# Layer 2's edge part run beside the last dense pass, its rows parked and put in place at the head of layer 3

## The chip, the cores and the metric

The kernel runs on one core of one Trainium2 chip. A core has five engines with a queue of instructions each: TensorE (PE, matrix products and transposes), VectorE (DVE), ScalarE (ACT), GpSimd (POOL, which here issues the indirect transfers that gather and scatter single rows) and SyncE (SP, which issues the plain transfers). Sixteen DMA engines carry the transfers. Each engine takes its instructions strictly in order and waits on semaphores that the others count up.

The metric is the device time of one launch in microseconds. Before the change it is 2868.36 (median of 3 runs, 2865.36 to 2872.12).

## The reference

A graph of 50000 nodes with rows of 128 features, 12500 edges, four layers, each followed by a residual and a layer norm:

```
x = _layernorm(x + L0(x, edge_attr, src, dst))   # relu([x | sum of x[src] | sum of edge_attr] @ W.T + b)
x = _layernorm(x + L1(x, (src, dst)))            # 8-head attention, batch norm over the nodes, relu, + x
x = _layernorm(x + L2(x, (src, dst)))
x = _layernorm(x + L3(x, edge_attr, weight, src, dst))

# layer 2 (here its dst is edge_index[0] = src of the graph)
h = features @ W_neigh.T + b_neigh
h_src = h[src]
edge_feats = abs(h[dst] - h_src)
new_h = concatenate([h_src, edge_feats]) @ W_edge.T + b_edge
seg_sum = segment_sum(new_h, dst); cnt = segment_sum(1, dst)
s = (h + seg_sum) / maximum(cnt, 1)
z = concatenate([features, s]) @ W_lin.T + b_lin

# layer 3: a product over the edges that end at a node; a node without edges has the product 1
node_h = segment_prod(h[src] * edge_feat * bf * cut, dst)
out = softplus(node_h @ W3 + b3) - log 2
```

Only a node at which an edge starts or ends needs the edge sums. For all the others a layer is a dense function of the node's own row. The kernel uses this: dense passes over all 50000 rows, and edge stages that recompute the rows with edges and overwrite them.

## The kernel before

Nodes go in 98 groups of 512 rows (97 whole ones, then 336 rows), four tiles of 128. Edges, padded to 98 tiles of 128, go in 25 groups of four tiles (the last has two). The stages follow each other, each in a block of its own that all engines enter and leave together:

- `sort_edges` sorts the edges by end and by start on PE and DVE and leaves the row numbers for gathers and scatters, and for each edge a flag that says whether the edge before it belongs to the same node (`joined`).
- the edge rows of layers 0 and 3 (`edge_rows_stage`) beside the dense pass of layer 0 (`dense_stage`, "d0").
- the edge parts of layers 0 and 1, the statistics of the batch norm.
- "d1": `dense_stage` for layer 1, beside `compose_stage`, which folds weights together for layers 2 and 3. Then `layer1_ends`, which overwrites the rows with edges: 98 scatters.
- "d2": `last_dense_stage`, layers 2 and 3 for nodes without edges in one pass. It writes to `last` a row of 256: the output of layer 2 and, beside it, that of layer 3.
- "e2": `layer2_ends`. For each edge group POOL gathers two times four tiles of rows from `x2` (L1966); PE turns them (L1997), forms the neighbour projections (L2007 to L2013), the edge matrix (L2022) and the outcome (L2031 to L2037); DVE scans counts and sums along the sorted edges (L2097, L2103) and measures two norms; POOL scatters the finished rows of 256 into `last` (L1978).
- "e3": `layer3_ends`. POOL gathers rows from `last` (L2206), so it has to see what e2 wrote; then products, norm, scatter (L2217).

e2 and e3 run alone. The edge part of e2 reads `x2` and writes `last`, d2 reads `x2` and writes all of `last`, so e2's scatters have to come after d2's stores.

What sets the order where two stages run beside each other is `run_stages`. It hands both stages' parts to `both_groups`, which writes out for every engine the same sequence of steps: a step takes one edge group and four node groups, in four sub-steps; in each sub-step first the edge parts that are booked for it, then the node parts of one node group. A part's lag says how many groups behind the newest it works. Nothing is reordered later; an engine that waits for a node part holds up the edge part behind it, and the other way round.

In a dense pass a node group goes: SP load (256 KB), PE turn (four transposes), ACT copy out of PSUM, PE project (bias and four products), then norm and store. In d0 and d1 DVE adds the residual (L1000), measures (L590, L598) and scales the four tiles (L614), ACT makes the inverse deviation with Ln and Exp (L604, L607). In d2 ACT squares and sums each of four tiles twice (L1115, L1126), with a square root; DVE takes reciprocals, scales (L1159, L1185) and adds (L1169). Because the row that layer 3 adds is one and the same for all nodes without edges, d2 needs no product for it.

Of the kernel before, what the change touches and what calls it, by code (L numbers as in the profile page):

```python
# [279 lines left out]
def sort_edges(nc, c, sh, t, o_end, o_start):  # L280
# [6 lines left out]
    with stage(nc) as (ctx, semaphore):  # L287
# [16 lines left out]
        joined = sb("joined", [128, 2, 128], BF16)  # L304
        banks = [ctx.enter_context(nc.psum_tensor(f"so_bank{k}", [128, 512], F32)) for k in range(2)]
# [4 lines left out]
        joined_stored, joined_in = sem("joined_stored"), sem("joined_in")  # L310

# [11 lines left out]
        with nc.Block() as block:  # L323
# [15 lines left out]
            def _(pe):  # L339
# [19 lines left out]
                last.then_inc(columns_turned, 1)  # L359

            @block.vector
            def _(dve):
# [110 lines left out]
                link(dve.tensor_scalar(o_start["other_at"][:, :], banks[1][:, 0:et], last_node, None, ALU.min))  # L473
# [413 lines left out]
def dense_stage(nc, ctx, semaphore, c, sh, tag, src, dst, weight, bias_m, eps, gram=None):  # L887
# [33 lines left out]
    def sync(sp):  # L921
# [14 lines left out]
        return [(0, load), (6, store)], finish  # L936
# [39 lines left out]
    def scalar(act):  # L976
# [9 lines left out]

        def finish():
            if gram is not None:
                act.wait_ge(gram_added, groups)
                act.activation(gram[:, :], gram_ps[:, 0:129], ACT.Copy).then_inc(x_t_out, 1)  # L990
        return [(0, copy), (3, deviation)], finish

    def vector(dve):
# [3 lines left out]
        def add(g, k, r, size):  # L997
            p, t = size
            dve.wait_ge(sum_made, g + 1)
            dve.scalar_tensor_tensor(flat(u[0:p, k % 4, 0:t, :]), summed[k % banks][0:p, 0:t * 128], 0.0,  # L1000
                                     flat(x[0:p, k, 0:t, :]), ALU.max, ALU.add).then_inc(u_made, 1)
# [8 lines left out]

        def scale(g, k, r, size):
# [9 lines left out]
        return [(2, add), (2, stats), (4, scale), (2, moments)], None  # L1021
    return {"sync": sync, "tensor": tensor, "scalar": scalar, "vector": vector}


def last_dense_stage(nc, ctx, semaphore, c, sh, w, src, table):
# [9 lines left out]
    def sem(name):  # L1035
# [7 lines left out]
    squares = sb("squares", [128, 2, NT, 128])  # L1043
    power, dev, inv, power2, dev2, inv2 = (sb(k, [128, 4, NT]) for k in ("power", "dev", "inv", "power2", "dev2", "inv2"))
    turned, summed, row_ps = [ps("turned0"), ps("turned1")], [ps(f"summed{k}") for k in range(4)], ps("row")
    x_in, stored = ([sem(f"{name}{k}") for k in range(LOADS)] for name in ("x_in", "stored"))
    (row_made, x_turned, x_t_out, sum_made, power_made, dev_made, inv_made, y_made, u2_made, power2_made, dev2_made,
     inv2_made, y2_made) = (sem(k) for k in (
         "row_made", "x_turned", "x_t_out", "sum_made", "power_made", "dev_made", "inv_made", "y_made", "u2_made",
         "power2_made", "dev2_made", "inv2_made", "y2_made"))  # L1050
# [22 lines left out]
    def tensor(pe):  # L1073
        pe.matmul(row_ps[:, :], c["onesb"][:, :], flat(w["lone_mc"][:, :, :]), start=True, stop=True) \
            .then_inc(row_made, 1)

        def turn(g, k, r, size):
            p, t = size
            pe.wait_ge(x_in[k], r * 16 + 16)
            if reused(g):  # L1080
                pe.wait_ge(x_t_out, g - 1)
            for j in range(t):
                last = pe.transpose(turned[k % 2][:, j * 128:j * 128 + p], x[0:p, k, j, :], c["ident"][0:p, 0:p])  # L1083
# [16 lines left out]
    def scalar(act):  # L1100
        def copy(g, k, r, size):
# [4 lines left out]
            act.activation(view(x_t[:, k % 2, :], p, t), view(turned[k % 2], p, t), ACT.Copy).then_inc(x_t_out, 1)  # L1106

        def measure(g, k, r, size):
            p, t = size
            s = k % 4  # L1110
            act.wait_ge(sum_made, g + 1)
            if reused(g, 1):
                act.wait_ge(power_made, g)
            for j in range(t):
                last = act.activation(squares[0:p, 0, j, :], summed[s][0:p, j * 128:(j + 1) * 128], ACT.Square,  # L1115
                                      accum_out=power[0:p, s, j:j + 1])
            last.then_inc(power_made, 1)

        def measure2(g, k, r, size):
            p, t = size  # L1120
            s = k % 4
            act.wait_ge(u2_made, g + 1)
            if reused(g, 1):
                act.wait_ge(power2_made, g)
            for j in range(t):
                last = act.activation(squares[0:p, 1, j, :], u2[0:p, s, j, :], ACT.Square,  # L1126
                                      accum_out=power2[0:p, s, j:j + 1])
            last.then_inc(power2_made, 1)

        def deviation(g, k, r, size):  # L1130
            p, t = size
            act.wait_ge(power_made, g + 1)
            act.activation(dev[0:p, k % 4, 0:t], power[0:p, k % 4, 0:t], ACT.Sqrt, bias=c["ln_eps"][0:p, :],
                           scale=1.0 / D).then_inc(dev_made, 1)

        def deviation2(g, k, r, size):
            p, t = size
            act.wait_ge(power2_made, g + 1)
            act.activation(dev2[0:p, k % 4, 0:t], power2[0:p, k % 4, 0:t], ACT.Sqrt, bias=c["ln_eps"][0:p, :],
                           scale=1.0 / D).then_inc(dev2_made, 1)  # L1140
        return [(2, measure), (0, copy), (2, deviation), (4, measure2), (4, deviation2)], None

    def vector(dve):
        dve.wait_ge(row_made, 1)

        def invert(g, k, r, size):
            p, t = size
            dve.wait_ge(dev_made, g + 1)
            dve.reciprocal(inv[0:p, k % 4, 0:t], dev[0:p, k % 4, 0:t]).then_inc(inv_made, 1)

        def scale(g, k, r, size):
            p, t = size
            s = k % 4
            if reused(g, 4):
                dve.wait_ge(stored[(k + 4) % LOADS], (r * 16 if k < 4 else r * 16 + 16))
                dve.wait_ge(u2_made, g - 3)
            dve.wait_ge(inv_made, g + 1)
            for j in range(t):
                last = dve.tensor_scalar(y[0:p, s, j, :], summed[s][0:p, j * 128:(j + 1) * 128],  # L1159
                                         inv[0:p, s, j:j + 1], None, ALU.mult)  # L1160
            last.then_inc(y_made, 1)

        def add(g, k, r, size):
            p, t = size
            s = k % 4
            dve.wait_ge(y_made, g + 1)
            if reused(g, 4):
                dve.wait_ge(y2_made, g - 3)
            dve.tensor_tensor(u2[0:p, s, 0:t, :], row_ps[0:p, 0:t * 128].rearrange("p (t f) -> p t f", f=D),  # L1169
                              y[0:p, s, 0:t, :], ALU.add) \  # L1170
                .then_inc(u2_made, 1)

        def invert2(g, k, r, size):
            p, t = size
            dve.wait_ge(dev2_made, g + 1)
            dve.reciprocal(inv2[0:p, k % 4, 0:t], dev2[0:p, k % 4, 0:t]).then_inc(inv2_made, 1)

# [9 lines left out]
        return [(3, invert), (5, invert2), (3, scale), (5, scale2), (3, add)], None  # L1187
# [3 lines left out]
def order_buffers(nc, ctx, sh, tag):  # L1191
# [6 lines left out]
    o["kept"] = ctx.enter_context(nc.sbuf_tensor(f"{tag}_kept", [128, sh["et"]], F32))  # L1198
# [5 lines left out]


def joined_stage(nc, semaphore, sh, t, o):

    joined_in = semaphore("os_joined_in")
# [1224 lines left out]
```

## Time and profile before

| what | value |
|---|---|
| median of 3 runs | 2868.36 us (2865.36 to 2872.12) |
| the profiled execution | 2877.34 us, its span 2875.5 us |
| busy share of the span: PE, DVE, ACT, POOL | 51%, 68%, 39%, 48% |
| d1 to its last store, with compose | about 1240 to 1531 us |
| d2, from SP's first load to its end | 1677 to 2018 us |
| e2 | 2019 to 2462 us |
| e3 | 2462 to 2875.5 us |
| granted TensorE clock, mean of the span | 0.794 |

The shares are means over stages with different limits. In d1 DVE is the busy engine, in d2 ACT, in e2 and e3 POOL issues transfers most of the time and the rest waits on it and on each other. The granted clock is 1 where TensorE runs at 2.4 GHz and 0.5 where it runs at 1.2 GHz; a value between is a mean over both.

### The profile page before, as it was taken

The page shows a single profiled execution, that of the slowest core. Times are in us where ns is not written, and L with a number is a line of the kernel's source. Part 1 is how long each engine was busy: PE and PEld are TensorE (multiplying, and loading weights), DVE is VectorE, ACT ScalarE, POOL GpSimd, SP SyncE. Part 2 cuts the span into 40 slices and gives each one's busy share as a digit, 9 for nine tenths or more (in the row PEclk, how much of TensorE's full clock was granted, in tenths as well). Part 3 has the DMA queues.
Part 4 walks back from the last instruction along what each step waited for, and adds up shares of the span by engine and source line. Part 5 has one row for each costly group of instructions (what it writes and reads, how often), then busy time and mean ns, then how long its engine had stood idle before and what let it go on. Part 6 is the DMA issues. An engine that isn't in the chain of part 4 may idle for free. (4 is left out here: it accounts for less than half of the span.)

```text
span 2875.5 us, 36748 instructions
## 1 busy us (share of the span) xinstructions
PE 1473.8 (51%) x8184; PEld 1165.8 (41%) x8318; DVE 1959.0 (68%) x7012; ACT 1130.1 (39%) x3738; POOL 1370.5 (48%) x1281
## 2 busy tenths in 40 slices
PE   0188888856663656456662136554467665121121
PEld 0078777845651323245551135444234333111111
DVE  6588777856672999989996538888265557244443
ACT  0055555521112666633332249999232222011111
POOL 0044444447776787300004710000777775677776
PEclk9999998978886777779995568999787778555555
DMA  0267667655541111035553247776211111222211
GB/s 19 73 192 231 204 200 215 208 160 151 150 136 41 44 39 43 18 107 190 189 188 109 91 146 240 242 247 231 61 57 57 57 57 55 77 64 62 64 56 39
DMA packets 253808, 345.78 MB, mean 120 GB/s; under 512 B 34642, under 2 KB 163124, under 8 KB 253441
## 3 DMA queue, kind: packets, MB, share of 16 engines
q1 hardware_dynamic: 208224, 245.23, 26.1%
q0 software_dynamic: 45472, 99.40, 12.4%
q14 instruction: 82, 0.66, 0.1%
q8 instruction: 30, 0.49, 0.1%
HBM read 181.26 MB, written 166.88 MB: 121 GB/s over the span
## 5 line engine op out<-in xcount | busy, mean ns | idle before, releaser
L1966 POOL DMA_INDIRECT e_xa<-x,by_start_own_at x98 | 108.8, 1110 | 381.9 <-SPq L1953 352.4
L1840 POOL DMA_INDIRECT x<-e_y,by_end_store_at x98 | 96.5, 985 | 390.3 <-DVE e_y L614 364.4
L707 POOL DMA_INDIRECT p_xs<-x,p_other_i x98 | 100.6, 1027 | 357.0 <-issue 219.5
L614 DVE TENSOR_SCALAR d_y<-d_u,d_norm_moments,d_norm_inv 128x128 f32<-128x128 f32 (+1 forms) x782 | 215.9, 345 | 0.0
L982 ACT ACTIVATE d_x_t<-d_turned 128x512 f32<-128x512 f32 x196 | 116.7, 595 | 243.6 <-PE d_turned L951 243.6
L951 PE MATMUL d_turned<-ident,d_x 128*128 128x128 f32 (+1 forms) x782 | 129.5, 290 | 152.0 <-DMA d_x<-x 151.2
L2233 PE MATMUL e_turned<-ident,e_message 128*128 128x128 f32 x98 | 26.9, 429 | 334.1 <-DVE e_product L2303 289.0
L590 DVE BATCH_NORM_STATS2 d_norm_stats<-d_u 128x6 f32<-128x128 f32 (+1 forms) x782 | 170.6, 281 | 6.8
L951 PEld LDWEIGHTS d_turned<-ident,d_x 128*128 128x128 f32 (+1 forms) x782 | 90.8, 146 | 188.3 <-DMA d_x<-x 115.4
L614 DVE TENSOR_SCALAR e_y<-e_u,e_norm_moments,e_norm_inv 128x128 f32<-128x128 f32 x294 | 82.8, 361 | 121.9 <-ACT e_norm_inv L607 77.4
L2233 PEld LDWEIGHTS e_turned<-ident,e_message 128*128 128x128 f32 x98 | 17.5, 217 | 340.8 <-issue 247.5
L1000 DVE SCALAR_TENSOR_TENSOR d_u<-d_summed,d_x 128x512 f32<-128x512 f32 x196 | 131.4, 670 | 30.2 <-PE d_summed L963 30.1
L1491 POOL DMA_INDIRECT at_xa<-x,by_end_own_at x98 | 127.0, 1296 | 41.5 <-issue 29.6
L2259 ACT ACTIVATE e_size<-e_out_ps 128x512 f32<-128x512 f32 (+1 forms) x25 | 14.7, 588 | 328.7 <-PE e_out_ps L2245 328.7
L1083 PE MATMUL d_turned<-ident,d_x 128*128 128x128 f32 x391 | 69.3, 305 | 137.5 <-DMA d_x<-x 137.5
L1978 POOL DMA_INDIRECT last<-e_rows,by_start_store_at x98 | 110.8, 1130 | 49.1 <-issue 29.4
L1491 POOL DMA_INDIRECT at_xb<-x,by_end_other_at x98 | 114.5, 1169 | 29.9 <-issue 29.9
L2217 POOL DMA_INDIRECT last<-e_y,e_store x98 | 110.2, 1125 | 32.5 <-issue 31.9
L2103 DVE TENSOR_TENSOR_SCAN e_seg_sum<-by_start_joined,e_seg_sum,e_new_h 128x512 f32<-128x512 f32 (+2 forms) x24 | 30.3, 1261 | 139.8 <-ACT e_new_h L2078 139.7
L1283 POOL DMA_INDIRECT e_rows<-rows_d,by_end_idx_at x98 | 99.3, 1013 | 45.8 <-issue 44.6
L1966 POOL DMA_INDIRECT e_xb<-x,by_start_other_at x98 | 105.6, 1078 | 29.9 <-issue 28.7
L2206 POOL DMA_INDIRECT e_xa<-last,e_own x98 | 100.7, 1028 | 39.7 <-issue 29.5
(436 smaller groups left out, 5812.0 us busy)
## 6 DMA issues: line engine op xcount, KB each, us to landing
d_x<-x SPq DMA_DIRECT2D x291, 256.0 KB, 3.2
x<-d_y SPq DMA_DIRECT2D x194, 256.0 KB, 2.0
last<-d_both SPq DMA_DIRECT2D x97, 512.0 KB, 2.9
rows_d<-p_row SPq DMA_DIRECT2D x24, 776.0 KB, 4.8
p_dist_row<-weight_flat SPq DMA_DIRECT2D x24, 256.0 KB, 4.4
p_ea<-edge_attr SPq DMA_DIRECT2D x24, 256.0 KB, 3.0
factors<-e_rows SPq DMA_DIRECT2D x24, 256.0 KB, 2.4
x_ends<-e_y SPq DMA_DIRECT2D x24, 256.0 KB, 3.3
```

Source lines behind the costliest of these rows:

```text
L590: last = dve.bn_stats(nm["stats"][0:p, s, j, :], rows[:, j, :])
L614: last = dve.tensor_scalar(out[:, j, :], rows[:, j, :], nm["moments"][0:p, s, j, 0:1], nm["inv"][0:p, s, j:j + 1], ALU.subtract, ALU.mult)
L707: pool.indirect_dma_start(out=xs[:, k, j, :], out_offset=None, in_=t["x"], in_offset=bass.IndirectOffsetOnAxis(ap=other_i[:, g * GT + j:g ...
L951: last = pe.transpose(bank[:, j * 128:j * 128 + p], x[0:p, k, j, :], c["ident"][0:p, 0:p])
L982: act.activation(view(x_t[:, k % 2, :], p, t), view(turned[k % banks], p, t), ACT.Copy).then_inc(x_t_out, 1)
L1000: dve.scalar_tensor_tensor(flat(u[0:p, k % 4, 0:t, :]), summed[k % banks][0:p, 0:t * 128], 0.0, flat(x[0:p, k, 0:t, :]), ALU.max, ALU.add) ...
L1283: pool.indirect_dma_start(out=rows[:, k, j, :], out_offset=None, in_=t["rows_d"][0:sh["ep"], :], in_offset=bass.IndirectOffsetOnAxis(ap=o[ ...
L1491: pool.indirect_dma_start(out=to[:, k, j, :], out_offset=None, in_=t["x1"], in_offset=bass.IndirectOffsetOnAxis(ap=numbers[:, g * GT + j:g ...
L1966: pool.indirect_dma_start(out=to[:, k, j, :], out_offset=None, in_=t["x2"], in_offset=bass.IndirectOffsetOnAxis(ap=numbers[:, g * GT + j:g ...
L1978: pool.indirect_dma_start(out=t["last"], out_offset=bass.IndirectOffsetOnAxis(ap=o["store_at"][:, g * GT + j:g * GT + j + 1], axis=0), in_ ...
L2206: pool.indirect_dma_start(out=to[:, k, j, :], out_offset=None, in_=halves, in_offset=bass.IndirectOffsetOnAxis(ap=numbers[:, g * GT + j:g ...
L2217: pool.indirect_dma_start(out=halves, out_offset=bass.IndirectOffsetOnAxis(ap=store[:, g * GT + j:g * GT + j + 1], axis=0), in_=y[:, k, j, ...
```

## The change

- e2 is no longer a stage of its own. `layer2_stage` has the edge parts, and `run_stages` writes them beside those of `last_dense_stage`, one edge group to four node groups. It has half of PSUM's eight banks, d2 the other half: d2's turned banks go from two to one, its sums from four to two.
- The finished rows are not scattered. SP stores them in the order of the edges to a new table `rows_l2`. `layer3_ends` begins by loading them back in 25 pieces of 512 KB and scattering them into `last`, 98 scatters, and waits for all of these before its first gather.
- In e2, `W_neigh` is folded into `W_edge` and `W_lin` beforehand (`wne`, `wnl`, `b2ne`, `bnl` in `compose_stage`), so three products with 512 columns go and the outcome is in two banks, one of which ACT scales by the inverse count. The counts come from the sort (two scans, a carry, a reciprocal, four transposes more), so e2's count scan, its logarithm and exponential, the numerator and the mean go.
- d2's norms: ACT squares a group in one instruction, DVE sums by `tensor_reduce`, ACT makes the inverse by Ln and Exp and scales the four tiles straight out of PSUM; DVE keeps the sum with the constant row and the second scaling. `compose_stage` no longer spreads that row into three parts.
- d1: the scaling of the four tiles moves from DVE to ACT, with a small DVE instruction for the shift, and the store waits one group longer.

```diff
 def dense_stage(...)                       # d0 with gram, d1 without
+        def scale(g, k, r, size):          # ACT
...
+                last = act.activation(y[0:p, s, j, 0:128], u[0:p, s, j, :], ACT.Identity,
+                                      scale=norm["inv"][0:p, s, j:j + 1], bias=shift[0:p, s, j:j + 1])
-        return [(0, copy), (3, deviation)], finish
+        return [(0, copy), (3, deviation), *([] if gram is not None else [(5, scale)])], finish
...
-        return [(2, add), (2, stats), (4, scale), (2, moments)], None
+        return [(2, add), (2, stats), (4, scale if gram is not None else shift_by), (2, moments)], None

 def last_dense_stage(...)
-            bank = summed[k % 4]
+            bank = summed[k % 2]
             pe.wait_ge(x_t_out, g + 1)
-            if reused(g, 4):
-                pe.wait_ge(y_made, g - 3)
+            if reused(g):
+                pe.wait_ge(y_made, g - 1)
...
+        def scale(g, k, r, size):          # ACT
...
+                last = act.activation(y[0:p, s, j, :], summed[k % 2][0:p, j * 128:(j + 1) * 128], ACT.Copy,
+                                      scale=inv[0:p, s, j:j + 1])
...
-        return [(2, measure), (0, copy), (2, deviation), (4, measure2), (4, deviation2)], None
+        return [(5, inverse2), (2, square), (0, copy), (3, inverse), (3, scale), (4, square2)], None
...
-        return [(3, invert), (5, invert2), (3, scale), (5, scale2), (3, add)], None
+        return [(5, scale2), (2, reduce), (3, add), (4, reduce2)], None

+def layer2_stage(nc, ctx, semaphore, c, sh, t, w, o, joined):
+    def sync(sp):
...
+            sp.dma_start(edge_rows(t["rows_l2"], g, tiles), rows[:, k, 0:tiles, :]).then_inc(stored[k], 16)
...
+        return [(5, store, 0)], finish
...
+        return [(0, gather, 0)], None      # POOL
...
+        return [(1, gaps, 0), (0, turn_own, 0), (2, combine, 1), (0, turn_other, 2), (1, edge, 2)], None     # PE
...
+        return [(3, lambda ...: norm_inverse(norm, ...), 0), (0, copy_own, 1), (1, absolute, 1),              # ACT
+                (2, mean, 2), (4, lambda ...: norm_inverse(norm2, ...), 0), (0, copy_other, 3), (1, take, 3)], None
...
+        return [(2, aggregate, 0), (3, scale, 1), (4, scale2, 2), (3, measure2, 2), (2, measure, 3)], None   # DVE

 def layer3_ends(...)
+                def load_back(g, k, r, tiles):       # SP
+                    if reused(g, 4):
+                        sp.wait_ge(put[k], r * 16 * GT)
+                    sp.dma_start(back[:, k, 0:tiles, :], edge_rows(t["rows_l2"], g, tiles)).then_inc(back_in[k], 16)
+                edge_rings(sp, sh, (0, load_back))
...
+                def put_back(g, k, r, tiles):        # POOL
+                    pool.wait_ge(back_in[k], r * 16 + 16)
...
+                edge_rings(pool, sh, (0, put_back), unrolled=True)
+                for k in range(4):
+                    pool.wait_ge(put[k], 16 * slot_tiles(sh, k, 4))

 def program(...)
-            run_stages(nc, sh, joined_stage(nc, inner_semaphore, sh, t, o_start),
+            run_stages(nc, sh, layer2_stage(nc, inner, inner_semaphore, c, sh, t, w, o_start, o["joined"]),
                        last_dense_stage(nc, inner, inner_semaphore, c, sh, w, t["x2"], t["last"]))
-            layer2_ends(nc, c, sh, t, w, o_start)
```

How the instructions stand now. First TensorE: before, e2's steps stood in a stretch of their own, after all of d2. This is the piece of one edge group there from its last turn to the head of its outcome (turned, h, gap, own and out are PSUM banks):

```order
L1998 MATMUL e_turned_b<-ident,e_xb 128x128
L2007 MATMUL e_h_ps<-e_xb_t,w_w2n_t 128x512
L2008 MATMUL e_gap_ps<-e_xa_t,w_w2n_t 128x512
L2009 MATMUL e_gap_ps<-e_xb_t,w_w2n_neg 128x512
L2013 MATMUL e_own_ps<-e_xa_t,w_w2n_t 128x512
L2031 MATMUL e_out_ps<-w_b2l_m,onesb 128x512
```

And this is what TensorE has in the merged stage in the first sub-step of a step and the start of the second (`e_` are layer 2's tiles, `d_` those of the dense pass):

```order
L2041 MATMUL e_edge_ps<-e_xa_t,w_w2n_t 128x512
L2042 MATMUL e_edge_ps<-e_xb_t,w_w2n_neg 128x512
L2027 MATMUL e_turned<-ident,e_xa 128x128 x4
L1130 REGISTER_ALU
L1132 MATMUL d_turned<-ident,d_x 128x128 x4
L1141 MATMUL d_summed<-w_bz_mc,onesb 128x512
L1144 MATMUL d_summed<-w_wz,d_x_t 128x128 x4
L2056 MATMUL e_far_ps<-w_bnl_m,onesb 128x512
L2060 MATMUL e_far_ps<-w_wnl,e_xa_t 128x128
L2061 MATMUL e_far_ps<-w_w2l_b,e_seg_sum 128x128
```

The edge parts stand between one node group's project (L1144) and the next one's turn (L1132). The outcome (from L2056 on: a bias, eight products, a bias and four more) is the longest of them.

Second, ScalarE in d2. One node group before:

```order
L1106 ACTIVATE d_x_t<-d_turned 128x512
L1133 ACTIVATE d_dev<-d_power,ln_eps 128x4
L1126 ACTIVATE d_squares,d_power<-d_u 128x128 x4
L1139 ACTIVATE d_dev<-d_power,ln_eps 128x4
L1115 ACTIVATE d_squares,d_power<-d_summed 128x128 x4
```

And the last sub-step of a step in the merged stage, layer 2's copy and its new edge features first:

```order
L2090 ACTIVATE e_xb_t<-e_turned 128x512
L2104 ACTIVATE e_new_h<-e_edge_ps,w_b2ne 128x512
L1196 ACTIVATE d_log<-d_power,ln_eps 128x4
L1201 ACTIVATE d_inv<-d_log 128x4
L1162 ACTIVATE d_squares<-d_summed 128x512
L1155 ACTIVATE d_x_t<-d_turned 128x512
L1168 ACTIVATE d_log<-d_power,ln_eps 128x4
L1171 ACTIVATE d_inv<-d_log 128x4
L1181 ACTIVATE d_both<-d_summed,d_inv 128x128 x4
L1190 ACTIVATE d_squares<-d_u 128x512
```

Eight small squares became two whole ones, and the four scalings (L1181) now stand on ScalarE behind the copy (L1155) and the inverse (L1171).

Third, GpSimd between layers 2 and 3. Before:

```order
L1978 DMA last<-e_rows,by_start_store_at 50000x256 x26
L1953 UNCONDITIONAL_BRANCH
L73 ISA
L2192 UNCONDITIONAL_BRANCH
L2206 DMA e_xa<-last,e_own 128x128
L2206 DMA e_xb<-last,e_other 128x128
```

Now:

```order
L2015 DMA e_xb<-x,by_start_other_at 128x128
L178 UNCONDITIONAL_BRANCH
L73 ISA
L2217 UNCONDITIONAL_BRANCH
L2225 DMA last<-e_back,by_start_store_at 50000x256 x98
L2244 DMA e_xa<-last,e_own 128x128
L2244 DMA e_xb<-last,e_other 128x128
```

All 98 scatters now stand in a row behind the merged stage and ahead of layer 3's first gather; before, all but the last 26 stood between gathers of layer 2.

## Rows read from the trace of the kernel before

**Rows 1.** Windows by stage: us, PE, PEld, DVE, ACT, POOL busy (count), PEclk, DMA share, GB/s.

```profile
141.00:590.00 449.00, 374.71 (x2830) 352.80 (x2879) 348.70 (x1460) 248.73 (x562) 196.63 (x195) 0.95 0.68 210
1280.00:1500.00 220.00, 138.14 (x1008) 120.93 (x1027) 217.26 (x1028) 86.81 (x238) 0.00 (x0) 1.00 0.58 188
1541.00:1667.00 126.00, 24.00 (x86) 15.30 (x86) 70.19 (x297) 27.30 (x67) 96.18 (x98) 0.50 0.29 88
1760.00:2000.00 240.00, 132.18 (x954) 116.35 (x970) 203.96 (x822) 235.75 (x1416) 0.00 (x0) 0.99 0.72 245
2019.00:2462.00 443.00, 267.24 (x901) 151.06 (x914) 239.83 (x738) 119.77 (x276) 325.20 (x294) 0.76 0.18 55
```

**Rows 2.** Timeline, d2's first transfer and turn, e3's first gather: start, duration, [idle, releaser].

```profile
1677.48 0.34 SPq L1212 DMA_DIRECT2D by_start_joined<-joined_rows  x1
...
1689.62 1.76 PE L1083 MATMUL d_turned<-ident,d_x 128*128 128x128 f32 x7 [11.51 <-DMA d_x<-x]
...
2463.66 1.05 POOL L2206 DMA_INDIRECT e_xa<-last,e_own  x1 [10.15 <-DVE e_store L2276]
```

**Rows 3.** Timeline of d1, one period of the dense pass.

```profile
1505.02 0.66 DVE L1000 SCALAR_TENSOR_TENSOR d_u<-d_summed,d_x 128x512 f32<-128x512 f32 x1
1505.14 0.30 ACT L604 ACTIVATE d_norm_log<-d_norm_moments,ln_eps 128x4 f32<-128x4 f32 x1 [1.12 <-DVE d_norm_moments L598]
...
1505.47 0.21 ACT L607 ACTIVATE d_norm_inv<-d_norm_log 128x4 f32<-128x4 f32 x1
...
1507.81 0.66 DVE L1000 SCALAR_TENSOR_TENSOR d_u<-d_summed,d_x 128x512 f32<-128x512 f32 x1
```

**Rows 4.** Timeline of ACT: whole and small tiles, none, one and two pointer operands.

```profile
1533.26 1.52 ACT L1792 ACTIVATE e_active<-mixed,shift,scale 128x512 f32<-128x512 f32 x2
...
1851.30 0.33 ACT L1126 ACTIVATE d_squares<-d_u 128x128 f32<-128x128 f32 x1
1851.50 0.22 ACT L1126 ACTIVATION_READ_ACCUMULATOR d_squares<-d_u 128x1 f32 x1
...
1853.07 0.26 ACT L1115 ACTIVATE d_squares<-d_summed 128x128 f32<-128x128 f32 x1
1853.23 0.20 ACT L1115 ACTIVATION_READ_ACCUMULATOR d_squares<-d_summed 128x1 f32 x1
...
2228.72 0.59 ACT L2051 ACTIVATE e_xb_t<-e_turned_b 128x512 f32<-128x512 f32 x1
2229.20 0.69 ACT L2073 ACTIVATE e_h_other<-e_h_ps,w_b2n 128x512 f32<-128x512 f32 x1
```

**Rows 5.** Timeline of PE in the stage with d0, at the full clock.

```profile
348.02 0.38 PE L960 MATMUL d_summed<-w_b_m,onesb 128*128 128x512 bf16 x1
348.24 1.05 PE L963 MATMUL d_summed<-w_w0x,d_x_t 128*128 128x128 f32 x8
349.13 0.60 PE L951 MATMUL d_turned<-ident,d_x 128*128 128x128 f32 x4
...
352.71 1.02 PE L724 MATMUL p_act<-p_radial,w_l3w 128*128 128x512 f32 x2
353.57 0.60 PE L951 MATMUL d_turned<-ident,d_x 128*128 128x128 f32 x4
354.01 1.06 PE L971 MATMUL d_gram<-d_y 128*128 128x129 f32 x8
```

**Rows 6.** Timeline of PE in that stage, after a wait.

```profile
360.10 0.65 PE L951 MATMUL d_turned<-ident,d_x 128*128 128x128 f32 x4 [3.05 <-DMA d_x<-x]
...
362.37 1.92 PE L963 MATMUL d_summed<-w_w0x,d_x_t 128*128 128x128 f32 x8 [0.22 <-issue]
```

**Rows 7.** Timeline of DVE in d2; its scan by lines (count, busy, mean ns, idle, releaser).

```profile
1850.92 0.86 DVE L1185 TENSOR_SCALAR d_both<-d_u,d_inv 128x128 f32<-128x128 f32 x4
1851.70 0.68 DVE L1169 TENSOR_TENSOR d_u<-d_row,d_both 128x512 f32<-128x512 f32 x1
...
L2103 DVE TENSOR_TENSOR_SCAN e_seg_sum<-by_start_joined,e_seg_sum,e_new_h 128x512 f32<-128x512 f32 (+2 forms) x24 | 30.3, 1261 | 139.8 <-ACT e_new_h L2078 139.7
```

More of the change, by code:

```diff
@@ L935, in finish @@
                 sp.wait_ge(y_stored[k], 16 * len(range(k, groups, LOADS)))
-        return [(0, load), (6, store)], finish
+        return [(0, load), (6 if gram is not None else 7, store)], finish
     def tensor(pe):
@@ L985, in deviation @@
             norm_inverse(norm, act, g, k % 4, *size)
+        def scale(g, k, r, size):
+            p, t = size
+            s = k % 4
+            act.wait_ge(shift_made, g + 1)
+            if reused(g, 4):
+                act.wait_ge(y_stored[(k + 4) % LOADS], (r * 16 if k < 4 else r * 16 + 16))
+            for j in range(t):
+                last = act.activation(y[0:p, s, j, 0:128], u[0:p, s, j, :], ACT.Identity,
+                                      scale=norm["inv"][0:p, s, j:j + 1], bias=shift[0:p, s, j:j + 1])
+            last.then_inc(y_made, 1)
         def finish():
@@ L1105, in copy, with square @@
                 act.wait_ge(sum_made, g - 1)
-            act.activation(view(x_t[:, k % 2, :], p, t), view(turned[k % 2], p, t), ACT.Copy).then_inc(x_t_out, 1)
-        def measure(g, k, r, size):
+            act.activation(view(x_t[:, k % 2, :], p, t), view(turned, p, t), ACT.Copy).then_inc(x_t_out, 1)
+        def square(g, k, r, size):
             p, t = size
-            s = k % 4
             act.wait_ge(sum_made, g + 1)
[L1112 to L1130, printed above, removed]
+            if reused(g):
+                act.wait_ge(power_made, g - 1)
@@ L1131, in deviation, with inverse @@
+            act.activation(flat(squares[0:p, k % 2, 0:t, :]), summed[k % 2][0:p, 0:t * 128], ACT.Square) \
+                .then_inc(squared, 1)
+        def inverse(g, k, r, size):
             p, t = size
             act.wait_ge(power_made, g + 1)
[L1133 to L1140, printed above, removed]
@@ L1141, in scalar @@
-        return [(2, measure), (0, copy), (2, deviation), (4, measure2), (4, deviation2)], None
[L1143 to L1149, printed above, removed]
+            act.activation(log[0:p, k % 4, 0:t], power[0:p, k % 4, 0:t], ACT.Ln, bias=c["ln_eps"][0:p, :],
+                           scale=1.0 / D).then_inc(log_made, 1)
@@ L1151, in scale @@
+            act.wait_ge(log_made, g + 1)
+            act.activation(inv[0:p, k % 4, 0:t], log[0:p, k % 4, 0:t], ACT.Exp, scale=-0.5).then_inc(inv_made, 1)
         def scale(g, k, r, size):
@@ new lines, in inverse2 @@
+        def inverse2(g, k, r, size):
+            p, t = size
+            act.wait_ge(power2_made, g + 1)
+            act.activation(log2[0:p, k % 4, 0:t], power2[0:p, k % 4, 0:t], ACT.Ln, bias=c["ln_eps"][0:p, :],
+                           scale=1.0 / D).then_inc(log2_made, 1)
+            act.wait_ge(log2_made, g + 1)
+            if reused(g, 4):
+                act.wait_ge(y2_made, g - 3)
+            act.activation(inv2[0:p, k % 4, 0:t], log2[0:p, k % 4, 0:t], ACT.Exp, scale=-0.5).then_inc(inv2_made, 1)
@@ L2172, in layer3_ends @@
         own, other, store = (sb(k, [128, sh["et"]], I32) for k in ("own", "other", "store"))
-        doubled = sem("doubled")
+        doubled, joined_in = sem("doubled"), sem("joined_in")
+        back = sb("back", [128, 4, GT, 2 * D])
+        back_in, put = ([sem(f"{name}{k}") for k in range(4)] for name in ("back_in", "put"))
         gathered = [sem(f"gathered{k}") for k in range(4)]
```

540 lines of the change are left out of this document (279 added, 261 removed).

## The prediction

> **What bounds the kernel now.** I read the table of windows by stage first, since the means of the page mix stages with different limits. In d1 VectorE is busy 217 of 220 us and ScalarE 87; in d2 ScalarE is busy 236 of 240 and the DMA engines 0.72; in e2 none is: POOL 325 of 443 us, PE 267, DVE 240, ACT 120, DMA 0.18 [rows 1]. e2 costs 443/25 = 17.7 us an edge group, while d2 and e2 want different things. So the question is what one merged step (one edge group, four node groups) costs, and what the scatters that are put off cost at the head of layer 3. The block that the change replaces runs from d2's first transfer (1677.48) to layer 3's first gather (2463.66): 786.2 us [rows 2].
>
> **The merged step, at the full clock.** One round of the node parts in the new order: project of group i-1 waits for the scaling of i-3, which frees its bank; that scaling stands on ScalarE behind the copy of group i, which waits for the turn of i; and that turn stands on TensorE behind the project of i-2 and the edge part. So the round is a loop of PE and ACT in turn, and neither hides the other:
> - PE project: 348.02 to 349.13, 1.11; in it the bias 0.22 and four products 0.89, so 0.22 each [rows 5].
> - PE edge part E, below.
> - PE turn: 0.65, since it starts on an idle engine (360.10) [rows 6].
> - ACT copy: pitch 2228.72 to 2229.20, 0.48 [rows 4].
> - ACT inverse: Ln to Exp 0.33, Exp 0.21: 0.54 [rows 3].
> - ACT scaling, four small tiles from PSUM. Pitch 0.16 (1853.07 to 1853.23), a pointer adds 0.10 (0.69 against 0.59): 3 x 0.26 + 0.36 = 1.14 [rows 4].
> - three hand-overs between engines, some 0.02 each.
>
> Together 4.0 us + E. TensorE's edge parts: a 512-column product takes 0.86 (352.71 to 353.57), a turn 0.44 (353.57 to 354.01) [rows 5]. Sub-step 0: two products and a turn, 2.16. Sub-step 1: two biases, twelve small products, 0.44 + 12 x 0.2225 = 3.1. Sub-step 2: a turn and two products, 2.16. Sub-step 3: nothing, but there ScalarE is the longer one with two edge copies (0.48 + 0.58), two inverses (0.54 and 0.43), two squares, copy and scaling, 4.6. The step is 6.15 + 7.1 + 6.15 + 4.6 = 24.0 us.
>
> Does another engine need longer? DVE's node part per sub-step is 0.86 for the second scaling and three passes of 0.69 (the two `tensor_reduce` over 512 columns are not in the trace; 0.68 is the pass of the same size, and both bounds, 0.4 and 1.3, leave the sum below 24) [rows 7]: 11.7. Its edge part was 240/25 = 9.6 in e2 and loses the count scan (as long as the sum's, 1.26) and two passes: 7.0 [rows 1, 7]. Sum 18.7 of 24. POOL issues eight gathers: at 126/98 = 1.29 us (98 scatters with an idle POOL queue) 10.3 [rows 1]. DMA: d2 moved a node group in some 3.5 us (341 us for 98) at a share of 0.72, and a step adds 1 MB, 4 us at d2's 245 GB/s [rows 1]: 14. All hidden, and they lose their cover only below some 19 us.
>
> **The clock.** TensorE ran at 0.95 of 2.4 GHz in the stage with d0 (busy 375 of 449 us), at 0.99 in d2 (132 of 240) and at 0.76 in e2 (267 of 443, with long waits between bursts) [rows 1]. After a wait of 3.05 the projection took 1.92 instead of 1.05, the 1.2 GHz level [rows 5, 6]. In the merged step PE waits 2.2 us in a round (copy, inverse, scaling), 2.9 in sub-step 3. PE's own work on the loop is 4 x 1.76 + 7.4 = 14.5 of 24, so at the half level a step would be 38.5 us. With a share h of the time at that level s = 24/(1 - 0.377 h), h being twice what the granted clock lacks of 1. The waits are shorter than in e2, the bursts thinner than beside d0; I take 0.91, h = 0.18, s = 25.75, and keep 1.00 (24.0) and 0.76 (h = 0.48, 29.3) as ends.
>
> The Trainium skill, "TensorE: Matmul & The Clock Gate", section "Why this matters for your kernels", says that idle gaps between bursts of matmuls throw the clock back, and asks for dense work. The rows on the 3.05 wait agree; by the rule the merged stage, which cuts every burst with a wait for ScalarE, would be the case at 0.76.
>
> **The block after.** Head: the joined row is still loaded ahead of the node rows on SP's queue, first turn 12.1 us in [rows 2]; steps 0 and 1 without combine, with the first turn of edges waiting for eight gathers: 33. Then 22 steps, then two node groups of step 24: 13.3. Then the edge pipeline runs dry (combine, two norms, store of the last groups): 37, an estimate, two of e2's periods. Then the loads back and 98 scatters at 1.29 [rows 1]: 126.1, with 7.1 for leaving the stage, the first load of 512 KB and the last landing. POOL does not wait for SP there: 512 KB to load and 512 KB to scatter per four scatters (5.2 us) are 200 GB/s, less than the 245 that d2 moved. Layer 3's 10.15 us of waiting for its indices [rows 2] now lies beside the scatters. Sum 12.1 + 33.2 + 13.3 + 37 + 133.2 = 228.8 plus 22 s. Against 786.2: 22 s - 557.4. At s = 25.75: +9.1.
>
> **d1 and compose.** d1's period is 1507.81 - 1505.02 = 2.79 us, and DVE is the engine that sets it [rows 1, 3]. Without the scaling DVE needs about 1.9, and ScalarE copy 0.48, inverse 0.44 (its tail lies beside the next instruction), four scalings with two pointers. Two pointers: 1.52 for two whole tiles against 0.48 + 0.59, 0.22 each; on the small pitch of 0.16 that is 0.38, on 0.20 (1851.30 to 1851.50) 0.42, and less where the first already holds the price of a source in SBUF; I take 0.39 [rows 4]. Period 0.48 + 0.44 + 1.56 = 2.48, ScalarE-bound. 0.3 us on the some 90 groups that run at this pace, less what the transfers take back: -26 (bounds 0 and -38). DMA would go from 188 to 211 GB/s; d2 held 245 [rows 1]. In compose DVE has about twelve small instructions fewer on balance, at 0.2 each (a quarter of 0.86) [rows 7]: -2, an estimate. In the sort the new chain (three short scans, four transposes, some small passes) runs while the joined row is on its way, which closes that stage: 0, and about 5 at these prices if that cover is gone.
>
> Here a rule speaks against the change: the Trainium skill, "ScalarE: Activation LUTs", section "Rules for kernel authors", wants multiplications and additions on VectorE. Rows agree on the price of one (DVE's four scalings 0.86, ScalarE's 1.14); by the rule d1 would stay at 2.79 and the total at the rival's price below. The rows on busy time say that VectorE is full there and ScalarE not.
>
> **Sum.** 22 s - 557.4 - 28 = 22 s - 585.4; with s = 25.75, -19. The profiled execution is 2877.3, 9 above the median of 2868.4; the difference is taken to the median: **2849**. Break-even is s = 26.6, a clock of 0.87.
>
> **Rivals.**
> 1. The clock holds at 1.00 (as in d1 and d2, where PE had shorter bursts [rows 1]): 22 x 24 - 585.4 = -57, 2811. Against it: d0's stage, with denser work, had 0.95.
> 2. Slower: the clock falls as in e2, 0.76, since each of PE's bursts ends in a wait for ScalarE. Each step is then 29.3: 22 x 29.3 - 585.4 = +59, about 2927. It decides below 0.87. For it: e2's own parts and waits are in there; against it: PE has four node groups more per step to do.
> 3. d1 gives nothing, because the transfers or the waits of ScalarE hold 2.79: -19 + 26 = +7, 2875. For it: SP's queue has two issues and a wait per group; against it: d2's GB/s.
> 4. The loop is not closed as I read it and the step goes at the pace of the busiest engine, 18.7 us: 22 x 18.7 - 585.4 = -174, about 2695. Against it: two banks and the order on ScalarE force it.
>
> **How the numbers follow.** Forecast 0.42 (its own range 2835 to 2862), rival 1 0.25, rival 2 0.20, rival 3 0.10, rival 4 0.03. What a measurement of this kernel can tell from no change is about 0.2%, 5.7 us. Faster: 0.30 of the forecast, rivals 1 and 4: 0.58. Slower: rival 2, half of rival 3, and 0.05 of the forecast for a drain or a head that is longer: 0.30. Same: the other half of rival 3 and 0.07 of the forecast: 0.12. The range of 8 in 10 goes from 2800 (rival 1 with d1's bound) to 2935 (rival 2).
>
> **What would show it.** Right: the merged stage lasts about 600 us to its last store and its steps some 25.8; TensorE's turns there wait for loads no longer, its projects wait for ScalarE's scaling (about 2 us, most sub-steps); DVE below 80% busy; 98 scatters in 126 us ahead of layer 3's first gather; d1's period 2.5 with ScalarE full. Wrong: projects that do not wait for the scaling (then rival 4), a granted clock below 0.87 in that stretch (rival 2), gathers that TensorE waits for, or SP's stores of layer 2 holding up the loads of node rows behind them, which the sum has at nothing since one store in four node groups waits for rows that are a sub-step old.

## The result

The changed kernel takes 2894.44 us (median of 4 runs, 2889.63 to 2900.41) against 2867.7 of before (4 runs): ratio 1.0094, 95% interval 1.0073 to 1.0115. It is slower by 27 us where 19 less were forecast; the time lies inside the range of 8 in 10 and outside the forecast's own range, which ended at 2862.

The page of the kernel after, some of its first lines (share of the span, then busy tenths and granted clock in 40 slices):

```profile
span 2890.9 us, 36189 instructions
...
PE 1459.5 (50%) x8445; PEld 1173.9 (41%) x8445; DVE 1810.7 (63%) x6246; ACT 1277.3 (44%) x3370; POOL 1342.1 (46%) x1281
...
PE   0188888856654656367742166666666610121121
...
DVE  6687777846664999878865246666666630243443
ACT  0055555511113666579972166666666620011111
...
PEclk9999999978876877689975598888888955555555
```

In the slices of the merged stage all three compute engines stand at 6 tenths, where d2 had ScalarE at 98% and e2 had POOL at 73% [rows 1]: nobody is full, and the clock is at 8 or 9 tenths.

The same windows as in [rows 1], of the kernel after (d1, the merged stage, its drain, layer 3):

```profile
core 0: us, PE busy (x) PEld busy (x) DVE busy (x) ACT busy (x) POOL busy (x), PEclk, DMA share, GB/s
...
1700.00:2310.00 610.00, 388.84 (x2093) 294.60 (x2092) 384.82 (x1198) 402.07 (x1241) 156.64 (x152) 0.87 0.44 148
2310.00:2346.00 36.00, 12.98 (x64) 10.15 (x63) 29.79 (x116) 16.36 (x59) 0.00 (x0) 0.70 0.38 135
1270.00:1470.00 200.00, 142.61 (x1055) 124.27 (x1054) 162.40 (x810) 197.28 (x567) 0.00 (x0) 1.00 0.64 212
2480.00:2890.00 410.00, 79.29 (x319) 68.32 (x319) 169.92 (x444) 58.00 (x125) 310.25 (x294) 0.53 0.21 59
```

Before, TensorE had 0.99 in d2 and 0.76 in e2; the merged stage has 0.87. d1 changed its bound: VectorE from 99% to 81%, ScalarE from 39% to 99%, 188 to 212 GB/s.

The borders of the block, on the timeline of the kernel after (start, duration; the rows that answer to [rows 2]):

```profile
1640.22 0.34 SPq L1992 DMA_DIRECT2D by_end_joined<-joined_rows  x1
...
1656.47 1.11 PE L2027 MATMUL e_turned<-ident,e_xa 128*128 128x128 f32 x4 [47.78 <-DMA e_xb<-x,by_start_other_at]
...
1694.05 0.60 PE L2027 MATMUL e_turned<-ident,e_xa 128*128 128x128 f32 x4
...
2297.40 0.38 PE L2027 MATMUL e_turned<-ident,e_xa 128*128 128x128 f32 x2
...
2345.76 103.70 SPq L2210 DMA_DIRECT2D e_back<-rows_l  x23
...
2349.84 1.02 POOL L2225 DMA_INDIRECT last<-e_back,by_start_store_at  x1 [142.33 <-DMA e_back<-rows_l]
...
2479.37 1.05 POOL L2244 DMA_INDIRECT e_xa<-last,e_own  x1 [3.46 <-DMA last<-e_back,by_start_store_at]
```

The three TensorE rows open steps 0, 2 and 24. Head and drain are what lies before step 2 and behind the start of step 24. So the block from SP's first transfer to layer 3's first gather went from 786.2 to 839.2 us, and its pieces stand beside the forecast's:

| piece | forecast | measured |
|---|---|---|
| head, steps 0 and 1 | 45.3 | 53.8 |
| 22 steps | 22 x 25.75 = 566.5 | 22 x 27.42 = 603.4 |
| half a step and the drain | 50.3 | 48.4 |
| loads back, 98 scatters | 133.2 | 133.6 |
| block less 786.2 | +9.1 | +53.0 |
| d1 and compose | -28 | -29.6 |

The last row is the time from d1's first transfer to the merged stage's, 437.4 before (1240.05 to 1677.48) and 407.8 after (1232.37 to 1640.22). The profiled executions differ by 15.4; the rest of the 27 is that the one of before lies 9.6 above its median and the one of after 1.7 below. d1 begins at 1240.05 in the one and at 1232.37 in the other, and between 1227 and 1238 in the profiles of the experiments, at 1233.29 in that of the kernel before with nothing but d1 changed: those 8 us lie within the spread of executions.

So the row that is wrong is the step: 36.9 us of the 43.9 by which the block came out longer than forecast. The head has 8.5 more, the drain 1.9 less.

### The profile page after: what moved, and what is told of

It reads as the page before. It is cut to its first block and busy times, and to the rows that moved or that the text cites. A ratio compares the mean times of both kernels' runs of the same rounds, so it can differ in the third digit from the quotient of the medians.

```text
span 2890.9 us, 36189 instructions
## 1 busy us (share of the span) xinstructions
PE 1459.5 (50%) x8445; PEld 1173.9 (41%) x8445; DVE 1810.7 (63%) x6246; ACT 1277.3 (44%) x3370; POOL 1342.1 (46%) x1281
## 3 DMA queue, kind: packets, MB, share of 16 engines
q0 software_dynamic: 45472, 99.40, 12.1%
## 5 line engine op out<-in xcount | busy, mean ns | idle before, releaser
L2015 POOL DMA_INDIRECT e_xa<-x,by_start_own_at x98 | 102.4, 1045 | 344.0 <-PE e_turned L2033 306.3
L1229 DVE TENSOR_TENSOR d_u<-w_lone_c,d_both 128x512 f32<-128x512 f32 x98 | 67.7, 690 | 220.1 <-ACT d_both L1181 219.8
L1008 ACT ACTIVATE d_x_t<-d_turned 128x512 f32<-128x512 f32 x196 | 114.6, 585 | 183.8 <-PE d_turned L977 183.8
L2323 DVE TENSOR_TENSOR e_message<-e_xb,e_factor 128x512 f32<-128x512 f32 (+1 forms) x25 | 17.2, 689 | 277.1 <-DMA e_xb<-last,e_other 277.1
L2225 POOL DMA_INDIRECT last<-e_back,by_start_store_at x98 | 96.5, 985 | 171.9 <-DMA e_back<-rows_l 143.9
L1141 PE MATMUL d_summed<-w_bz_mc,onesb 128*128 128x512 bf16 x98 | 40.5, 413 | 236.7 <-ACT d_both L1181 236.7
L1020 ACT ACTIVATE d_y<-d_u,d_shift,d_norm_inv 128x128 f32<-128x128 f32 x391 | 159.9, 480 | 0.2 <-issue 0.2
L1155 ACT ACTIVATE d_x_t<-d_turned 128x512 f32<-128x512 f32 x98 | 58.3, 594 | 203.2 <-PE d_turned L1132 202.9
L1528 POOL DMA_INDIRECT at_xa<-x,by_end_own_at x98 | 124.0, 1265 | 41.5 <-issue 29.6
L1144 PE MATMUL d_summed<-w_wz,d_x_t 128*128 128x128 f32 (+1 forms) x782 | 126.5, 315 | 0.0
L1144 PEld LDWEIGHTS d_summed<-w_wz,d_x_t 128*128 128x128 f32 (+1 forms) x782 | 124.0, 226 | 3.9
```

The costliest lines, as they stand in the source:

```text
L1020: last = act.activation(y[0:p, s, j, 0:128], u[0:p, s, j, :], ACT.Identity, scale=norm["inv"][0:p, s, j:j + 1], bias=shift[0:p, s, j:j + 1])
L1144: last = pe.matmul(bank[0:p, j * 128:(j + 1) * 128], x_t[:, k % 2, j * 128:j * 128 + p], w["wz"][:, :], start=False, stop=True, skip_group ...
L1528: pool.indirect_dma_start(out=to[:, k, j, :], out_offset=None, in_=t["x1"], in_offset=bass.IndirectOffsetOnAxis(ap=numbers[:, g * GT + j:g ...
L2015: pool.indirect_dma_start(out=to[:, k, j, :], out_offset=None, in_=t["x2"], in_offset=bass.IndirectOffsetOnAxis(ap=numbers[:, g * GT + j:g ...
L2225: pool.indirect_dma_start(out=t["last"], out_offset=bass.IndirectOffsetOnAxis(ap=o_start["store_at"][:, g * GT + j:g * GT + j + 1], axis=0 ...
```

## What a step does

The list of what TensorE waited for, from 1700 to 2300 in the kernel after (total, times, longest):

```profile
PE d_summed L1141 <- ACT d_both L1181: 216.6, 87, 3.1
```

It is TensorE's only entry: 87 times, 2.5 us each, the project waits for ScalarE's scaling. A little over one step on the timeline of TensorE (a step's rounds are the intervals between L1141; the first interval here is the round of the second sub-step, and the outcome and the turns are left out):

```profile
2000.04 0.58 PE L1141 MATMUL d_summed<-w_bz_mc,onesb 128*128 128x512 bf16 x1 [2.38 <-ACT d_both L1181]
2000.42 1.91 PE L1144 MATMUL d_summed<-w_wz,d_x_t 128*128 128x128 f32 x8
...
2008.87 0.38 PE L1141 MATMUL d_summed<-w_bz_mc,onesb 128*128 128x512 bf16 x1 [2.38 <-ACT d_both L1181]
2009.09 1.05 PE L1144 MATMUL d_summed<-w_wz,d_x_t 128*128 128x128 f32 x8
...
2015.11 0.38 PE L1141 MATMUL d_summed<-w_bz_mc,onesb 128*128 128x512 bf16 x1 [2.37 <-ACT d_both L1181]
2015.32 1.05 PE L1144 MATMUL d_summed<-w_wz,d_x_t 128*128 128x128 f32 x8
...
2019.82 0.38 PE L1141 MATMUL d_summed<-w_bz_mc,onesb 128*128 128x512 bf16 x1 [3.01 <-ACT d_both L1181]
2020.03 1.43 PE L1144 MATMUL d_summed<-w_wz,d_x_t 128*128 128x128 f32 x8
2021.25 1.92 PE L2041 MATMUL e_edge_ps<-e_xa_t,w_w2n_t 128*128 128x512 f32 x2
2022.96 1.53 PE L2042 MATMUL e_edge_ps<-e_xb_t,w_w2n_neg 128*128 128x512 f32 x2
...
2027.65 0.61 PE L1141 MATMUL d_summed<-w_bz_mc,onesb 128*128 128x512 bf16 x1 [2.29 <-ACT d_both L1181]
2028.05 1.91 PE L1144 MATMUL d_summed<-w_wz,d_x_t 128*128 128x128 f32 x8
```

The round of the second sub-step takes 8.83 us, forecast 7.1: after its wait of 2.38 the projection takes 1.91 instead of 1.05, the 1.2 GHz level. The rounds of the third and fourth take 6.24 and 4.71, forecast 6.15 and 4.6. Then, after the wait of 3.01, the projection takes 1.43 and the next product 1.92 instead of 1.02, and the round of the first sub-step takes 7.83 instead of 6.15. The clock comes back in the second product, and is down again after the next wait of 2.29. Other steps differ: in 8 of the 22 it is the third round that takes some 7.9. On the mean of the 22 steps the four rounds take 7.35, 8.17, 6.85 and 5.00 us, so each of them is longer than forecast.

ScalarE in the same stretch, the round that ends at 2015.11:

```profile
2012.77 0.60 ACT L1155 ACTIVATE d_x_t<-d_turned 128x512 f32<-128x512 f32 x1 [1.58 <-PE d_turned L1132]
...
2013.26 0.29 ACT L1168 ACTIVATE d_log<-d_power,ln_eps 128x4 f32<-128x4 f32 x1
2013.58 0.20 ACT L1171 ACTIVATE d_inv<-d_log 128x4 f32<-128x4 f32 x1
2013.82 1.14 ACT L1181 ACTIVATE d_both<-d_summed,d_inv 128x128 f32<-128x128 f32 x4
```

Copy, inverse, scaling, in a row behind TensorE's turn, 0.48, 0.56 and 1.14 as forecast: the loop is as it was drawn.

## The experiments

Three accounts were to be told apart. The clock: the step would be some 24.4 us if TensorE stayed at 2.4 GHz. The loop: it would be shorter still if the scaling did not stand behind the copy. The rival: ScalarE and VectorE need that long whatever their order, and the clock is an onlooker. The kernel before was timed again beside the experiments, with a median of 2860.88 us beside e1 to e4 and 2862.22 beside e5 to e8, so 7 and 5 less than beside the result. Each ratio is to that time, and a gain against the changed kernel is the difference to that time added to the 26.7 us that the change lost.

**e1.** Filler for TensorE in its waits: products whose outcome nobody reads, into a PSUM bank of their own, `fill` (the line that sets it up is left out).

```diff
             last.then_inc(x_turned, 1)
+            for j in range(9 if k % 4 == 3 else 6):
+                pe.matmul(fill[:, 0:128], c["ident"][:, :], w["wz"][:, :], start=True, stop=True)
```

> The changed kernel with nothing taken away: TensorE multiplies the identity with a weight matrix into a bank that nobody reads, six times behind each turn of a node group (nine behind the fourth of a step), while it would wait for ScalarE. Clock theory: a merged step is some 24.4 us at 2.4 GHz and 27.4 as it is because TensorE falls to 1.2 GHz in the waits; with the waits filled the granted clock of the stage goes from 0.87 to about 1.00, the step to 24.4, and the kernel to 2894 - 22 x 3.0 = 2828. Rival (the step is set by the work of ScalarE and VectorE, the clock is an onlooker): 2894, or more by what the added products delay.

Measured 2823.21 us, ratio to before 0.9866 (0.9835 to 0.9897). Windows of that run (the columns of [rows 1]):

```profile
1700.00:2200.00 500.00, 416.06 (x3041) 357.42 (x3039) 356.77 (x1119) 370.28 (x1151) 154.21 (x150) 1.00 0.51 169
```

The clock is 1.00 and the step (2227.96 - 1692.24)/22 = 24.35 us, between the turns that open steps 2 and 24. No useful instruction was taken away or moved, and 64 us went. The onlooker rival falls, and the working at full clock stands: 24.35 for a forecast of 24.0, with rounds of 6.25, 7.17, 6.24 and 4.68 us.

**e2.** ScalarE scales first.

```diff
-        return [(5, inverse2), (2, square), (0, copy), (3, inverse), (3, scale), (4, square2)], None
+        return [(5, inverse2), (3, inverse), (3, scale), (2, square), (0, copy), (4, square2)], None
```

> The changed kernel with one list in another order: ScalarE does the inverse and the scaling of a node group ahead of the square and the copy of the newer ones. Loop theory: the step is long because project waits for a scaling that stands behind the copy of a turn that stands behind the last project; with the scaling first PE and ACT work side by side and the step goes to the busiest engine's pace, 18 to 21 us: 2894 - 22 x 7 = about 2740. Rival one (only the clock matters): the order changes nothing, 2894 within 10. Rival two (two banks are too few whatever the order): 2894 or more.

Measured 2734.04 us, ratio 0.9550 (0.9528 to 0.9572). Windows of that run, and what TensorE waited for there from 1700 to 2100:

```profile
1700.00:2100.00 400.00, 303.92 (x1799) 234.34 (x1799) 334.45 (x1047) 343.75 (x1072) 159.19 (x152) 0.89 0.60 200
```

```profile
PE d_summed L1141 <- ACT d_both L1181: 93.3, 47, 4.1
PE e_far_ps L2056 <- DVE e_seg_sum L2129: 0.5, 2, 0.3
```

The other half of the loop was ScalarE's copy, which waited for TensorE's turn. That wait in the same stretch, in the changed kernel and in e2:

```profile
ACT d_x_t L1155 <- PE d_turned L1132: 118.2, 47, 3.8
```

```profile
ACT d_x_t L1155 <- PE d_turned L1132: 17.0, 12, 1.9
```

VectorE and ScalarE went from 63% and 66% to 84% and 86% of the time; the step is (2145.32 - 1690.37)/22 = 20.7 us, at a clock of no more than 0.89. TensorE's project still waits for the scaling in 47 of some 77 rounds, but ScalarE hardly waits for TensorE any more: the loop is open. The order of one list on one engine was worth 154 us, nearly six times what the whole change lost. Rivals one and two fall, and two banks are enough.

**e3.** The kernel before with d1's scaling on ScalarE, nothing else of the change (the first part of the diff above).

> The kernel before with one part of the change: in d1 ScalarE scales the four tiles instead of VectorE. Theory: VectorE was the bound of that stage, its period goes from 2.79 to some 2.5 us, and the kernel from 2868 to about 2840 (-28). Rival (by the rule that multiplications belong on VectorE; ScalarE or the transfers hold the period): no change, 2868, or slower.

Measured 2833.54 us, ratio 0.9900 (0.9877 to 0.9923), 27 us less than before, where the prediction had 26 for d1 alone. Its window of d1 reads as the changed kernel's:

```profile
1270.00:1470.00 200.00, 143.06 (x1057) 124.74 (x1056) 162.31 (x810) 197.27 (x568) 0.00 (x0) 1.00 0.66 212
```

**e4.** The two halves of the merged stage one after the other.

```diff
-            run_stages(nc, sh, layer2_stage(...), last_dense_stage(...))
+            run_stages(nc, sh, layer2_stage(...))
+        with stage(nc) as (inner, inner_semaphore):
+            run_stages(nc, sh, None, last_dense_stage(...))
```

> The changed kernel with the two halves of the merged stage run one after the other, layer 2's edge part first, then the dense pass, all else as it is. It shows what the merging itself hides. Loop theory: the dense pass alone has rounds of 4.0 us, 98 of them 390 us (341 in the kernel before), and the edge part alone between 260 us (its gathers back to back) and 443 (as in the kernel before); merged they took 705, so the merging hides little, 0 to 130 us, and the whole comes to 2850 to 3025. Rival (the merging is worth what it hides of 443 + 341): the two apart take 780 or more, the whole 2970 or more.

Measured 2996.75 us (one run, with the profile). Windows of the edge part and of the dense part:

```profile
1640.00:1930.00 290.00, 204.31 (x1034) 136.46 (x1034) 174.70 (x663) 107.33 (x299) 200.90 (x196) 0.93 0.33 99
1960.00:2440.00 480.00, 243.96 (x1198) 206.98 (x1198) 262.54 (x658) 344.65 (x1034) 0.00 (x0) 0.68 0.44 152
```

The edge part alone ends in some 295 us (from 1639.5 to the landing of a store issued at 1930.0), near its gathers back to back. The dense part alone takes some 515, with a node store every 5.06 us (1954.9 to 2445.6 in 97 intervals) and not 4.0, so the expected 390 us were too few: TensorE waits in every round and is at 0.68. In the kernel before the pass took 341. From SP's first transfer to the first scatter the two take 814 us apart and 710 merged (1640.22 to 2349.84), so merging hides 104. The total fits both accounts, so it doesn't tell them apart; its parts do the bookkeeping. Before: 341 + 443 = 784. Now: 515 + 295 - 104 hidden + 134 of loads and scatters = 840. Layer 2's edge part is 148 us shorter by itself, but 134 of them come back behind it, and the dense pass in its new form gives away more than the merging hides.

**e5 and e6.** Which of the waits costs the clock: filler behind the fourth turn of a step alone (`range(9 if k % 4 == 3 else 0)`), and behind the first three alone (`range(0 if k % 4 == 3 else 6)`).

> The changed kernel with filler products (nine) only behind the fourth turn of each step, the round in which TensorE has no edge part and waits 3.0 us. First theory: the clock falls once a step, after that round, and comes back in the second round of the next; this filler alone then gives most of what the whole filler gave (2823): 2820 to 2840. Rival: the waits of 2.4 us in the other three rounds pull the clock down as much, and this gives a quarter to a half: 2855 to 2880.

> The counterpart: six filler products behind the first three turns of each step, none in the fourth round. First theory: the clock still falls after the fourth round, and what is gained is small, 2875 to 2900, or worse since at 1.2 GHz the filler is longer than the wait. Rival: 2840 or less.

Measured 2850.73 us (ratio 0.9966, 0.9949 to 0.9983) and 2846.48 us (0.9941, 0.9913 to 0.9968). Windows of the one and of the other:

```profile
1700.00:2100.00 400.00, 277.16 (x1761) 224.59 (x1760) 273.99 (x854) 284.88 (x884) 134.22 (x129) 0.94 0.49 165
```

```profile
1700.00:2100.00 400.00, 302.89 (x2061) 250.19 (x2060) 274.12 (x854) 286.27 (x892) 135.44 (x132) 0.96 0.49 164
```

None of the four numbers held: both runs lie between the two accounts, nearer to the rival's. e5 gains 38 us and e6 42, where both fillers together gain 64, and the steps are 25.60 and 25.31 us: filling any of the waits helps. The rounds between the projects (L1141) show why two parts add up to more than the whole. Their means over the 22 steps, in us:

| round of sub-step | changed kernel | e1, all filled | e5, fourth | e6, first three |
|---|---|---|---|---|
| first | 7.35 | 6.25 | 6.29 | 7.30 |
| second | 8.17 | 7.17 | 7.55 | 7.17 |
| third | 6.85 | 6.24 | 6.70 | 6.23 |
| fourth | 5.00 | 4.68 | 5.05 | 4.68 |

The long wait of the fourth round costs the first round of the next step 1.05 us: e5 gives it back, e6 leaves it. The other three waits cost the second, third and fourth rounds, which e6 gives back whole. The second round is helped by either filler, by 0.62 of its 1.00 us in e5, and so counts twice in the two gains. So the fourth round costs about a third of the loss, and the first theory saw only that part.

**e7.** e2, and one of VectorE's edge parts in another sub-step.

```diff
-        return [(2, aggregate, 0), (3, scale, 1), (4, scale2, 2), (3, measure2, 2), (2, measure, 3)], None
+        return [(2, aggregate, 0), (3, scale, 1), (4, scale2, 1), (3, measure2, 2), (2, measure, 3)], None
```

> Scaling first as before, and VectorE's second scaling of layer 2 moved from the third sub-step to the second. With the loop open the step is 20.8 us, VectorE is busy 84% and ScalarE waits for it in the fourth round (0.93 us for the second power). Theory: VectorE's load by sub-step (4.2, 4.0, 6.0, 5.0 us) sets the pace, evened out to 4.2, 5.1, 4.9, 5.0 the step goes to some 19.5: 2734 - 22 x 1.3 = 2705. Rival (ScalarE's own 17.5 us and the hand-overs set it): 2734 within 8.

Measured 2700.89 us, ratio 0.9457 (0.9416 to 0.9497). ScalarE's waits for the second power (`d_power` L1237), from 1700 to 2100, in e2 and in e7:

```profile
ACT d_log L1196 <- DVE d_power L1237: 20.4, 23, 1.7
```

```profile
ACT d_log L1196 <- DVE d_power L1237: 4.6, 5, 1.4
```

20.4 us became 4.6, the fourth round 4.70 instead of 5.48 on the mean, and the step (2109.98 - 1684.43)/22 = 19.3. With the loop open, the load by sub-step sets the pace, and evening it out pays. The granted clock from 1700 to 2100 rose as well, from 0.89 to 0.94; how much of the gain is due to that is not separated.

**e8.** e7 with filler in the fourth round.

> The same with nine filler products behind the fourth turn. Theory: with the loop open TensorE is off the path except at 1.2 GHz, where its work of 14.5 us is 29; the clock goes from 0.89 to 0.95 or more and the step loses up to 1 us: 2685 to 2705. Rival: TensorE is off the path at either level, no change against the run without filler, or slower by what the filler delays.

Measured 2692.81 us, ratio 0.9409 (0.9373 to 0.9444).

```profile
1700.00:2100.00 400.00, 339.70 (x2351) 280.05 (x2349) 361.79 (x1137) 373.57 (x1174) 172.73 (x158) 1.00 0.65 217
```

The clock goes from 0.94 to 1.00 and the step from 19.3 to 19.0, but the interval overlaps that of e7: whether the filler still gains anything is not settled. Both versions beat the kernel before by over 5%, and e7 does it without idle work.

## Why the prediction was wrong

- The loop, the order of its parts and the prices were right. At 2.4 GHz the step is 24.35 us (e1) for a forecast of 24.0, and its rounds are 6.25, 7.17, 6.24 and 4.68 for 6.15, 7.1, 6.15 and 4.6; the 0.35 is worth 8 us in 22 steps. VectorE, POOL and the DMA engines were hidden as said.
- The step that failed is "The clock": "The waits are shorter than in e2, the bursts thinner than beside d0; I take 0.91". It is 0.87, and a step costs 3.07 us for it (27.42 less 24.35), not 1.75: 29 us in 22 steps. The conversion was a little small too: with 0.87 and 24.35 the prediction's formula gives 27.0, and 27.42 was measured. The mechanism and the slower rival were named, with the point from which it decides; 0.91 was a guess between the means of other stages. The prediction gave TensorE's waits rightly, 2.2 and 2.9 us in a round (2.3 to 3.0 in the step shown), but did not set them beside those of d2, which ran at 0.99 [rows 1]. What TensorE waited for there, from 1690 to 2000 in the kernel before:

```profile
PE d_turned L1083 <- DMA d_x<-x: 136.4, 83, 11.5
```

Without the first load's 11.5 that is 1.5 us each. The page of the Trainium skill that was cited against the change, "TensorE: Matmul & The Clock Gate", section "Why this matters for your kernels", pointed the right way, and e1 agrees with it: with the gaps filled the clock is 1.00. The 0.76 that the prediction read from the rule was too low.

- Break-even was close, s = 26.6 by the sum, so the 37 us on the steps carried the sign. The head was 8.5 us longer: its first turn began 16.2 us after SP's first transfer instead of 12.1, at the half level (1.11), and steps 0 and 1 took 37.6 us instead of 33.2. The sign of "about 600 us to its last store" did not follow from the prediction's own sum, which has 662 up to the loads back; 705.5 were measured.
- d1 and compose: -28 forecast, -29.6 by the traces; d1 alone: -26 forecast, -27 in e3. The period of d1 is 1443.73 - 1441.22 = 2.51, on the timeline of ScalarE after:

```profile
1441.22 0.29 ACT L629 ACTIVATE d_norm_log<-d_norm_moments,ln_eps 128x4 f32<-128x4 f32 x1
1441.54 0.20 ACT L632 ACTIVATE d_norm_inv<-d_norm_log 128x4 f32<-128x4 f32 x1
1441.70 1.65 ACT L1020 ACTIVATE d_y<-d_u,d_shift,d_norm_inv 128x128 f32<-128x128 f32 x4
1443.25 0.58 ACT L1008 ACTIVATE d_x_t<-d_turned 128x512 f32<-128x512 f32 x1
1443.73 0.29 ACT L629 ACTIVATE d_norm_log<-d_norm_moments,ln_eps 128x4 f32<-128x4 f32 x1
```

- Here the other page of the Trainium skill, "ScalarE: Activation LUTs", section "Rules for kernel authors", did not decide: the four scalings take ScalarE 1.55 us (1441.70 to 1443.25, forecast 1.56), more than four on VectorE in [rows 7], and the move gains all the same, since VectorE was full.
- The loads back and the 98 scatters came out as said, 133.6 for 133.2. They remain, with TensorE, VectorE and ScalarE idle.
- The rival of a step at the busiest engine's pace got 0.03, with the reason that banks and order force the loop. For this kernel that was right as to the order; the banks force nothing (e2). But the order was one line of the change, and 18.7 us was the floor that e2 and e7 came near (20.7 and 19.3).

## What to carry over

When two stages run beside each other in a fixed order, write down one round as a chain across engines, with who waits for whom, before adding up busy times: here all three compute engines were under 70% busy, and one list put in another order took over 5% off the kernel. Put the operation that frees a buffer ahead of the ones that wait for new input. And look at TensorE's clock round by round, with its waits beside those of a stage whose clock is known, before taking a value between the means of other stages.

## What the runs showed of the hardware

TensorE's granted clock rose with work that computes nothing: 0.87 without filler, 0.94 and 0.96 with filler in a part of the waits, 1.00 with all (e5, e6, e1). At the lower level the projection took 1.91 us instead of 1.05. TensorE was busy 64% of the merged stage (389 of 610 us) at 0.87, 55% of d2 before (132 of 240) at 0.99 [rows 1], and 51% of the dense part in e4 (244 of 480) at 0.68: the share of busy time alone doesn't tell it. The waits differ: 1.5 us each in d2, 2.5 in the merged stage and in e4's dense part (231.6 us in 93 waits), 1.0 with all the filler of e1 (83.7 in 82). They don't tell it alone either, since the merged stage, with edge parts between its waits, kept 0.87 and the dense part 0.68.
